# First attention layer of a fused two-layer kernel rewritten around 32-row array tiles

## The diff under test

The first layer is built by a new function, `masked_attention`; the second still by `attention_layer`. A step is now one head and both query tiles. Scores of two heads are issued together in 32-row tiles of the array, alternating; a 32-row tile holds two heads, and the keys come in two copies, one per head parity, with the other head's 16 rows multiplied by zero when PSUM is emptied (no DMA). Wq and the mask are negated, so that the row reduction is a minimum and gives minus the maximum directly, and exp runs with scale -1. v is packed (two heads to 32 columns, placed by parity), so z and Wo have 2 tiles, not 4. The bias b1 becomes one more matmul per hidden tile, and Relu writes the high part straight from PSUM. Buffers: 4 score banks (were 2), 4 masked-score buffers (were 2), 1 bank for transposed probabilities (were 2), 2 banks for granules (were 3).

```diff
+def masked_attention(nc, prefix, x_in, ctx_in, x_out, xn_out, w, gate, absmax, ident, eps_tile, minus_half):
+    DH = 16
+    RT = 32
+    HPT = P // DH
+    ROWS = P // RT
+    STEPS = H
+    ZT = H // HPT
+    EB, PB, SB, MB, ZB = 2, 4, 4, 4, 2
+    SC = 4
+    granules = [(0, "H2", -2, 1), (1, "H3", -2, 0), (2, "CT", 1, 1), (3, "Y", -2, 0), (4, "K", 1, 1), (5, "Y", -2, 0),
+                (6, "O", -1, 1), (8, "V", 1, 0), (11, "X5", -1, 1), (11, "XT", 1, 0), (13, "Q", 1, 0), (14, "H0", -1, 1),
+                (15, "H1", -1, 0)]
...
+        ps_scores = [t.ps(f"ps_scores{i}", [P, TT, S]) for i in range(SC)]
+        ps_pT = t.ps("ps_pT", [P, TT, TT, P])
+        ps_z = t.ps("ps_z", [P, 512])
+        ps_misc = [t.ps(f"ps_misc{i}", [P, 512]) for i in range(2)]
...
+                def hidden(out, tile0):
+                    for j in range(2):
+                        c = slice((tile0 + j) * P, (tile0 + j + 1) * P)
+                        nc.tensor.matmul(out[:, j * S:(j + 1) * S], b1_rows[:, c], ones[:, :], start=True, stop=False)
+                        last = matmul_split(nc, out[:, j * S:(j + 1) * S],
+                                            [((w1[0][:, k, c], w1[1][:, k, c]), (x5T[0][:, k, :], x5T[1][:, k, :]))
+                                             for k in range(DT)], start=False)
+                    return last
...
+                def pair_scores(b, s):
+                    tile, half, row = s // HPT, s % HPT // ROWS, s % ROWS
...
+                    pe.wait_ge(max_done, b.at()(2 * STEPS, 2 * (s - SC + 2)))
+                    passes = [(1, 0), (0, 1), (0, 0)]
+                    for qt in range(TT):
+                        for n, (q_half, k_half) in enumerate(passes):
+                            for j in range(2):
+                                rows_j = slice((row + j) * RT, (row + j + 1) * RT)
+                                ins = nc.tensor.matmul(ps_scores[(s + j) % SC][:, qt, :],
+                                                       qT[q_half][rows_j, b.par(), tile, qt * P:(qt + 1) * P],
+                                                       k_blocks[k_half][rows_j, b.par(), tile, half, :],
+                                                       start=n == 0, stop=n == len(passes) - 1)
+                                if qt == TT - 1 and n == len(passes) - 1:
+                                    ins.then_inc(scores_full, 1)
+
+                def body(b):
+                    for s in range(STEPS):
+                        if b.on(0) and s % 2 == 0:
+                            pair_scores(b, s)
+                        exists, r = step(b, s - 5)
+                        if exists and r % HPT == HPT - 1:
...
+                            for kt in range(TT):
+                                for half in range(2):
+                                    for row in range(ROWS):
+                                        last = nc.tensor.matmul(
+                                            ps_z[RT * row:RT * (row + 1), 0:S],
+                                            v[:, b.par(off), kt, z * ROWS + row, 2 * half:2 * half + 2, :],
+                                            pT[:, z % ZB, kt, half * ROWS + row, :], start=kt == 0 and half == 0,
+                                            stop=kt == TT - 1 and half == 1)
+                            last.then_inc(z_full, 1)
+                        exists, r = step(b, s - 3)
+                        if exists:
+                            pe.wait_ge(probs_done, b.at()(STEPS, s - 3 + 1))
+
+                            pe.wait_ge(pT_done, b.at()(STEPS, s - 3))
+                            for kt in range(TT):
+                                for qt in range(TT):
+                                    last = nc.tensor.transpose(ps_pT[:, kt, qt, :],
+                                                               probs[:, r % PB, qt, kt * P:(kt + 1) * P], ident[:])
+                            last.then_inc(pT_full, 1)
...
+                        nc.scalar.activation(hT[0][:, 2 * g:2 * g + 2, :], whole(m), ACT.Relu).then_inc(hi[m], 1)
+                    elif m == "K":
+                        act.wait_ge(scores_full, b.at(off - 1)(STEPS, 0))
+                        for half in range(2):
+                            ins = nc.scalar.activation(k_blocks[0][:, par, :, half, :], whole(m), ACT.Copy, bias=0.0,
+                                                       scale=own_half[:, half:half + 1])
+                        ins.then_inc(hi[m], 1)
...
+                        nc.vector.scalar_tensor_tensor(hT[1][:, tiles, :], whole(m), 0.0, raw(hT[0][:, tiles, :]), ALU.max,
+                                                       ALU.subtract).then_inc(done[m], 1)
...
+                                nc.vector.tensor_tensor_reduce(
+                                    out=scores_masked[:, s % MB, qt, :], in0=ps_scores[s % SC][:, qt, :], in1=minus_mask[:, qt, :],
+                                    scale=1.0, scalar=-LOWEST, op0=ALU.add, op1=ALU.min,
+                                    accum_out=minus_max[:, s % SB, qt:qt + 1]).then_inc(max_done, 1)
...
-        attention_layer(nc, "a0", a["x"], a["ctx_1024"], x1, xn1,
+        masked_attention(nc, "a0", a["x"], a["ctx_1024"], x1, xn1,
```

More of the change, by code:

```diff
@@ L750, in body @@
                         for n, off, slots in ((0, 1, LN_X), (1, -1, LN_O), (2, -2, LN_Y), (LNS - 1, LAST, LN_OUT)):
+                            if s == slots[0] and b.on(off):
+                                inverse_deviation(b, off, n)
+                        if s == LN_O[1] and b.on(-1):
+                            at = b.at(-1)
+                            pool.wait_ge(x5_normal, at(TT, TT))
+                            nc.gpsimd.tensor_tensor(x5[:], x5[:], row("g1"), ALU.mult).then_inc(x5_step, 1)
+                            pool.wait_ge(x5_step, at(2, 1))
+                            nc.gpsimd.tensor_tensor(x5[:], x5[:], row("be1"), ALU.add).then_inc(x5_step, 1)
@@ new lines, in body @@
+                        if s == ADD_XN and b.on(-1):
+                            pool.wait_ge(x5_step, b.at(-1)(2, 2))
+                            nc.gpsimd.tensor_tensor(x5[:], x5[:], xn[:, b.par(-1)], ALU.add).then_inc(x5_done, 1)
+                        if s == ADD_B2 and b.on(-1):
+                            pool.wait_ge(x5_done, b.at(-1)(1, 1))
+                            pool.wait_ge(done["Y"], b.at(-1)(1, 0))
+                            nc.gpsimd.tensor_tensor(x5_b2[:], x5[:], row("b2"), ALU.add).then_inc(x5_b2_done, 1)
@@ L1548, in program @@
                          "g2": a["L0_xattn_g2"], "be2": a["L0_xattn_be2"]},
-                        gates[:, 0:1], absmax[:, 0:1], ident, eps_tile, minus_half, 16, True)
+                        gates[:, 0:1], absmax[:, 0:1], ident, eps_tile, minus_half)
         x2 = out if stop == 2 else dram("x2", [B, S, D])
```

383 lines of the change are left out of this document (added).

## The program it belongs to

```python
# q = layernorm(x); k = v = ctx; D = 256, H = 16, DH = 16, FF_H = 1024
qh = (q @ Wq).reshape(B, S, H, DH).transpose(0, 2, 1, 3)
kh = (k @ Wk).reshape(B, S, H, DH).transpose(0, 2, 1, 3)
vh = (v @ Wv).reshape(B, S, H, DH).transpose(0, 2, 1, 3)
score = jnp.einsum('bhqd,bhkd->bhqk', qh, kh) / scale + mask
attn = jax.nn.softmax(score, axis=-1)
z = jnp.einsum('bhqk,bhkd->bhqd', attn, vh)
z = z.transpose(0, 2, 1, 3).reshape(B, S, D) @ Wd
x = layernorm(z, g1, be1) + q
ff = jax.nn.relu(x @ W1 + b1) @ W2 + b2
return layernorm(ff + x, g2, be2)     # x_out = x_in + tanh(g) * this
```

## The kernel as it stood

| | before |
|---|---|
| time, median of 3 | 4647.9 us (4644.9 to 4648.55) |
| profiled execution: time, span | 4644.9 us, 4644.9 us |
| PE busy | 3798.5 us (82%) |
| DVE busy | 3261.4 us (70%) |
| ACT busy | 2750.8 us (59%) |
| POOL busy | 1494.4 us (32%) |
| first attention layer | from the start to about 1700 us |

### Profiler output for the unedited kernel

One profiled execution on the slowest core, in us unless ns is written; L12 is line 12 of the kernel. 1 busy time (PEld: TensorE's weight loads), 2 busy tenths in 40 slices (PEclk: granted clock), 3 DMA queues, 4 the chain that ended last, 5 costly groups with the idle time before them and its releaser, 6 DMA issues. The chain is left out here.

```text
span 4644.9 us, 95069 instructions
## 1 busy us (share of the span) xinstructions
PE 3798.5 (82%) x26947; PEld 3095.3 (67%) x26956; DVE 3261.4 (70%) x8181; ACT 2750.8 (59%) x7032; POOL 1494.4 (32%) x1616
## 2 busy tenths in 40 slices
PE   5999999989998956649999999999999969770039
PEld 4777777777777742337777777777777759670039
DVE  5887888888888857866666666666666546568777
ACT  4666666666666625536666666666666635359743
POOL 3555555555555530003333333333333300000000
PEclk9999999999999977879999999999999989895569
DMA  2111111111111111240010000000010026210433
GB/s 68 37 38 32 34 41 37 34 33 45 33 34 34 35 35 59 75 140 13 26 32 23 23 23 30 28 23 23 23 35 23 14 88 200 65 34 0 149 109 111
DMA packets 193329, 225.44 MB, mean 49 GB/s; under 512 B 20736, under 2 KB 183296, under 8 KB 193024
## 3 DMA queue, kind: packets, MB, share of 16 engines
q1 hardware_dynamic: 188416, 197.41, 13.8%
q10 hardware_dynamic: 4608, 25.17, 1.7%
HBM read 130.23 MB, written 75.50 MB: 44 GB/s over the span
## 5 line engine op out<-in xcount | busy, mean ns | idle before, releaser
L747 POOL TENSOR_TENSOR a_probs<-a_exps,a_inv_sums 128x512 f32<-128x512 f32 x1024 | 1078.1, 1053 | 1547.4 <-DVE a_inv_sums L716 1544.6
L333 ACT COPY a_pT<-a_ps_pT 128x512 f32<-128x512 f32 x1024 | 593.9, 580 | 602.2 <-PE a_ps_pT L485 545.9
L578 ACT ACTIVATE a_exps<-a_scores_masked,a_minus_max 128x256 f32<-128x256 f32 x1024 | 514.3, 505 | 468.5 <-DVE a_minus_max L706 467.5
L485 PE MATMUL a_ps_pT<-c_ident,a_probs 128*128 128x128 f32 x4096 | 621.3, 274 | 22.7 <-POOL a_probs L747 22.4
L485 PEld LDWEIGHTS a_ps_pT<-c_ident,a_probs 128*128 128x128 f32 x4096 | 499.0, 140 | 196.0 <-POOL a_probs L747 69.1
L709 DVE TENSOR_REDUCE a_minus_max<-a_ps_scores 128x2 f32<-128x512 f32 x512 | 353.6, 691 | 359.8 <-PE a_ps_scores L73 315.2
L578 ACT ACTIVATE a_exps<-a_ps_scores,a_minus_max 128x256 f32<-128x256 f32 x1024 | 481.7, 481 | 95.7 <-DVE a_minus_max L709 90.3
L700 DVE CUSTOM_DVE_ANT_0 a_scores_masked<-a_ps_scores,a_mask 128x256 f32<-128x256 f32 x1024 | 394.3, 420 | 170.6 <-PE a_ps_scores L73 97.3
L502 PE MATMUL a_ps_z<-a_pT,a_v 128*32 128x256 f32 (+1 forms) x4096 | 414.6, 388 | 46.0 <-DVE a_zT_lo L722 23.8
L71 PE MATMUL a_ps_scores<-a_k_blocks,a_qT_lo 128*128 128x512 f32 x1024 | 419.1, 409 | 10.2 <-DVEq L705 6.8
L72 PE MATMUL a_ps_scores<-a_k_blocks,a_qT_hi 128*128 128x512 f32 x1024 | 405.7, 396 | 0.0
(11 more groups left out here) (283 smaller groups left out, 11403.2 us busy)
## 6 DMA issues: line engine op xcount, KB each, us to landing
up_dram<-f1u_staged ACTq DMA_DIRECT2D x32, 768.0 KB, 3.9
f1b_up<-up_dram SPq DMA_DIRECT2D x32, 768.0 KB, 4.2
a_ctx<-in_ctx SPq DMA_DIRECT2D x64, 256.0 KB, 2.9
a_k_blocks<-a_kT SPq DMA_DIRECT2D x512, 32.0 KB, 2.0
x<-a_x_new SPq DMA_DIRECT2D x64, 256.0 KB, 2.2
xn<-a_xn_new SPq DMA_DIRECT2D x64, 256.0 KB, 2.2
a_x<-in_x SPq DMA_DIRECT2D x32, 256.0 KB, 2.9
a_x_res<-in_x SPq DMA_DIRECT2D x32, 256.0 KB, 2.8
```

The costliest lines, as they stand in the source:

```text
L333: copy(pT[:, z % ZB, :, j:j + 2, qt * P:(qt + 1) * P], ps_pT[r % 2][:, :, :, :]).then_inc(pT_done, 1)
L485: last = nc.tensor.transpose(ps_pT[r % 2][:, kt, h, :], probs[:, r % PB, h, kt * P:(kt + 1) * P], ident[:])
L578: nc.scalar.activation(exps[:, s % EB, h, :], src[:, h, :], ACT.Exp, bias=minus_max[:, s % SB, h:h + 1], scale=1.0, accum_out=sums[:, s % ...
L747: nc.gpsimd.tensor_tensor(probs[:, r % PB], exps[:, r % EB], inv_sums[:, r % SB, :].unsqueeze(2).broadcast_to([P, 2, S]), ALU.mult).then_i ...
```

## Expected

TensorE was taken to bound the first layer (46.7 of 51 us busy); 5 us less per batch gives 46 us, 160 us over 32 batches, plus perhaps 10 of set-up: 4480 us, range 4375 to 4595, chance of faster 0.89.

## Measured

The kernel now needs 5.3% more time.

The kernel takes 4893.88 us (median of 4 runs, 4888.51 to 4897.52) against 4648.23 us before: 1.0526 times the time, 95% interval 1.0513 to 1.0539. It is slower by 246 us. The loss lies in the first layer: from the first matmul of the second stage to the end the program takes 2914.2 us, where it took 2908.0.

A forecast was written before the change was run, and what follows sets the result against it.

The forecast's parts named there:

- TensorE's saving: First layer: less matmul work on TensorE, 5 us per batch together, from 51.2 to 46 us.
- 1.7 net from the smaller output and v projections against the bias: TensorE per batch: output product saves 1.4 us, v projection 1.3, added bias matmuls cost 1.0; net 1.7 us.
- 3.5 from the scores: Scores in alternating row tiles: 11 us per batch becomes 6, plus 1.5 for tile-shape changes; 3.5 us saved.
- The rival in which row tiles don't overlap: First-layer scores stay at 11 us per batch; part of the case of about 4720 us; slower given chance 0.08.
- the prediction had allowed 1.5: Scores on TensorE: an estimated 1.5 us per batch for 16 changes of tile shape.
- So 46 us per batch: First layer: a batch of 16 steps falls from 51.2 us by 5 us; 32 batches save 160 us.
- the shorter work of VectorE and the waits from fewer banks together at nothing net: First layer: VectorE's savings (negation 4 us per batch, cast, subtraction) only shorten waits; fewer banks add waits; nothing net.
- the set-up, taken as 10 us shorter: Set-up before the batches: without the zeroing of keys, perhaps 10 us saved once.
- GpSimd was counted as free: First layer: GpSimd listed as busy 28.0 of 51 us, with no term for it in the sum.
- The slower case: First layer: scores stay 11 us, single-bank waits cost 4 us a batch against 1.7 saved; about 4720 us, slower chance 0.08.

## Looking back

### Why the prediction was wrong

**The main cause.** The change takes work from TensorE, but the new order of the steps, sixteen to a batch, leaves it too little in some and too much in others, and the engines, each in its own fixed order, then wait for one another while TensorE's clock falls: the first layer takes 59.2 us per batch, not 51.3. From 600 to 1500 us a batch holds 723.6 / 15.1 = 47.9 us in which TensorE is busy and (900 - 723.6) / 15.1 = 11.7 in which it is idle; before it was 819.4 / 17.6 = 46.6 and (900 - 819.4) / 17.6 = 4.6. ScalarE waits 1.06 us per step for TensorE's transposes where it waited 0.24. Three places lose 15.4 us per batch, and all other steps gain 7.5: the two long halves of the down projection (5.9), the steps 10 and 11 in which TensorE has almost nothing to do, waits for GpSimd and drops to 1.2 GHz (6.2), and the jump of the loop, where VectorE stands still while a burst of transfers is under way (3.3).

Treating all three at once, with the row tiles and the buffers left as they are, brought 4893.9 us down to 4717.2, 177 of the 246 us lost: the down projection in four parts, the output layer norm two steps earlier, 29 idle matmuls per batch against the low clock, and GpSimd's gains and biases on 32 of 256 columns only. Not all of that is order. A new order alone, with all work kept, gave back 57 us (4836.5). The cut on GpSimd leaves out work that the kernel before does in full.

**TensorE's saving was about right.** The prediction gave 5 us per batch: 1.7 net from the smaller output and v projections against the bias, 3.5 from the scores. The counts bear out the first (per batch 12 matmuls for the output product, not 24, and 8 for the bias). A pair of scores takes 0.91 us at full clock, 8 x 0.91 = 7.3 us per batch against 11.0, which is 3.7, or 3.0 with the 0.09 us by which each pair starts late. The rival in which row tiles don't overlap is out: two of them start every 0.12 us, which was the time of one 256-column matmul. The Trainium skill, "TensorEngine Tiling (Array Packing)", section "Key Properties", says that tiles work in parallel and that a change of tile shape drains the engine; the trace agrees with the first, and for the second it has starts 0.20 to 0.22 us apart at three places of a pair where 0.12 is the pace, together about 0.28 us per pair or 2.2 per batch; the prediction had allowed 1.5.

**The step that failed** is "So 46 us per batch": it took 5 us off TensorE's busy time, kept its idle time (4.5 us) and its clock, and put the shorter work of VectorE and the waits from fewer banks together at nothing net. That is 41.7 us busy and 4.5 idle; the runs showed 47.9 and 11.7, so 6.2 us are missing in the busy time, which the lower clock stretched, and 7.2 in the waits. Of the 11.7 us 61.8 / 15.1 = 4.1 are for VectorE to empty a bank of the granules (the projections and feed-forward products between the steps), most of it behind its standstill at the jump of the loop, and 40.2 / 15.1 = 2.7 for GpSimd's probabilities.

Before, TensorE was busy from one copy of transposed probabilities to the next in ten of the sixteen steps and set the pace there. With less to do it no longer sets it everywhere: in steps 2 and 12 ScalarE is busy all through (1.95 and 2.43 us), TensorE 1.32 and 0.69; in step 3 TensorE is, 6.5 us. What is won in the short steps doesn't shorten the long ones. The sum over the sixteen steps of the busiest engine's time, worked out from sixteen batches of each trace, is 48.5 us before and 54.0 after. A small term was off too: the set-up, taken as 10 us shorter, is 2 us shorter (the first copy of transposed probabilities starts at 60.9 us, before at 62.9).

**The clock was not in the sum at all.** Before, the granted clock was 0.99 from 600 to 1500 us; after, 0.82. In a stretch of 2 us with TensorE busy 0.47 us it fell (0.72 on the mean), in the next it stood at 0.50 (1.2 GHz), and the product of probabilities and v then took 3.57 us instead of 1.87. The Trainium skill, "TensorE: Matmul & The Clock Gate", section "What's actually happening", has these two states and idleness as the reason; the trace agrees. Adding 45 useless matmuls per batch where TensorE waited held the clock at 0.95 and made the kernel 95 us faster, 4798.9 us.

**GpSimd was counted as free,** since it is busy only 28 us of a batch. Moving one layer norm put five row operations of 1.3 us and four divisions of 1.05 into four steps, 10.6 us almost in a row. With the gains and biases cut to 32 of 256 columns, and nothing else changed, the kernel took 4812.2 us, 82 less. VectorE's normalisations from SBUF are slower beside it: that of y took 1.10 us on the mean and that of xn 1.29, where they took 0.57 and 0.50 before, while the same operation from PSUM (`a_x`) stayed at 0.54. The rows after, then before:

```profile
L1153 DVE TENSOR_SCALAR a_xn<-a_x,a_mean_var,a_rstd 128x256 f32<-128x256 f32 x30 | 37.5, 1290 | 0.4
L1153 DVE TENSOR_SCALAR a_y<-a_y,a_mean_var,a_rstd 128x256 f32<-128x256 f32 x30 | 31.8, 1100 | 0.0
L1153 DVE TENSOR_SCALAR a_x<-a_ps_misc,a_mean_var,a_rstd 128x256 f32<-128x256 f32 x30 | 14.9, 539 | 3.8 <-POOL a_rstd L1267 3.8
...
L607 DVE TENSOR_SCALAR a_y<-a_y,a_mean_var,a_rstd 128x256 f32<-128x256 f32 x36 | 18.9, 565 | 0.0
L607 DVE TENSOR_SCALAR a_xn<-a_x,a_mean_var,a_rstd 128x256 f32<-128x256 f32 x36 | 16.6, 502 | 0.0
```

With the normalisation of y moved three steps later, away from GpSimd's operations, it took 0.41 us and the kernel 4863.2 us, 31 less. A third normalisation went the other way with the change, from 1.05 to 0.57 us, so the order decides which of them is slowed.

**The slower case named the wrong wait.** The prediction's other side, 4720 us, came from row tiles that don't overlap and 0.25 us of waiting per step, 4 us per batch, for the single bank of transposed probabilities. Waits were the right kind of cause, but this one measured 23.9 / 15.1 = 1.6 us per batch, and with two banks again (and three for scores) the kernel took 4899.1 us, no better.

**What stays open.** 69 us remain after all three repairs. Repairs taken together gave less than their sum: moving the output layer norm two steps earlier gave 30 us alone, the 45 idle matmuls 95, and both together 94; time taken out of steps 0 and 1 came back in steps 14 and 15. A part of that is TensorE's own: with the idle matmuls in, it waits once per iteration of the loop for nothing that the profile shows, 2.2 us with these alone and 2.9 with both, and without them it has no such wait. That the fixed order inside ScalarE (copy of step s - 3 before the exponentials of step s) is the link fits its wait of still 0.92 us per step, but no run changed that order. The third bank for granules was never given back, so what it would save of TensorE's 4.1 us per batch is not known.

Why VectorE stands still at the loop's jump is not shown either. It lasts 6.0 us per iteration with the transfers there and 2.0 in the kernel before; 4.4 remained when the output norm, and with it the transfers, came two steps earlier. The trace has packets of the instruction queue at these places, 8 KB each: every one of the 13 waits before and the 26 after ended 1.7 to 2.3 us after such a packet started. Before, it started within 0.3 us of the wait's begin; after, about 2 us into the first wait of an iteration, with a second packet and a second wait behind it. This fits an engine that waits for its instructions, and a packet held up by the transfers, but the packets don't name their engine and no run changed the length of the code alone.

### What to carry to other kernels

When a bottleneck engine gets less to do, redo the schedule with it: list each step's work per engine, and take the sum over the steps of the longest engine's time, not the sum of the old bottleneck; waits come on top (here 54.0 us against 59.2 measured). Keep its work in even portions and keep some in every step, since here an underfed TensorE also ran at half clock. Read the waits per step of the engines that used to be hidden before promising the saved time.

### What the runs showed of the hardware that was not expected

- 45 matmuls that compute nothing, put into TensorE's waits in each batch, made the kernel 1.9% faster (4893.9 to 4798.9 us); the granted clock rose from 0.82 to 0.95.
- VectorE stood still 4.2 and then 1.6 us at the jump of the loop while four 256 KB transfers were under way, and 4.4 us in all when these came 3 to 5 us earlier; the kernel before had one such wait of 2.0 us. Each of these waits ended 1.7 to 2.4 us after an 8 KB packet of the instruction queue started.
- A normalisation on VectorE that reads and writes SBUF took 0.41 us with no GpSimd operation beside it, and 1.10 and 1.29 us on the mean in the two places where GpSimd was busy all through. Busy GpSimd doesn't always slow it: one took 0.50 us before, with GpSimd busy all through. The Trainium skill, "SBUF — State Buffer", section "SBUF: two separate sides", gives a port pair that the two engines share as an exclusive lock; that the operation from PSUM kept its 0.54 us agrees.
